# Three stages of a decoder rewritten: linear attention by pieces, feed-forward by tile, delta stage in 64-token chunks

**Profile.** One profiled execution on the slowest core, in us unless ns is written; L12 is line 12 of the kernel. 1 busy time (PEld: TensorE's weight loads), 2 busy tenths in 40 slices (PEclk: granted clock), 3 DMA queues, 4 the chain that ended last, 5 costly groups with the idle time before them and its releaser, 6 DMA issues. The chain is left out here.

```text
span 2539.1 us, 41332 instructions; the slowest of 8 cores (2378.4 to 2539.1 us)
## 1 busy us (share of the span) xinstructions
PE 1908.3 (75%) x11560; PEld 1164.1 (46%) x11560; DVE 1370.0 (54%) x2878; ACT 1080.3 (43%) x2612; POOL 847.7 (33%) x1512
## 2 busy tenths in 40 slices
PE   7999788883666567677677677868777788876784
PEld 3444344332333244445445454545555556555462
DVE  0544566775677555455546455646555566653225
ACT  1111167564666454344435344435444455542212
POOL 1111011102666504334443533544353345443000
PEclk9999899887887788788879788889888899885797
DMA  6000051100000012432221333234333232134610
GB/s 188 17 17 1 17 166 34 34 22 16 1 1 1 1 49 38 50 44 26 46 45 21 45 47 25 46 46 49 23 48 45 47 29 47 31 36 84 196 41 9
DMA packets 174445, 109.78 MB, mean 43 GB/s; under 512 B 110736, under 2 KB 153104, under 8 KB 170896
## 3 DMA queue, kind: packets, MB, share of 16 engines
q1 hardware_dynamic: 172496, 97.43, 22.5%
q10 hardware_dynamic: 1728, 9.71, 1.2%
HBM read 97.52 MB, written 9.04 MB: 42 GB/s over the span
## 5 line engine op out<-in xcount | busy, mean ns | idle before, releaser
L1439 PE MATMUL bank<-da_x_t,da_weights 128*128 128x512 f32 x1024 | 526.0, 641 | 15.6 <-issue 14.1
L1848 POOL TENSOR_SCALAR da_diff<-da_diff,da_cum 128x128 f32<-128x128 f32 x256 | 182.1, 728 | 525.8 <-DMA da_diff<-da_decay_sums 525.7
L1439 PEld LDWEIGHTS bank<-da_x_t,da_weights 128*128 128x128 f32 x1024 | 189.4, 205 | 162.7 <-issue 160.1
L1873 POOL TENSOR_TENSOR da_outer_product<-da_blocks_inv,da_blocks_in 128x126 f32<-128x126 f32 (+22 forms) x496 | 188.6, 380 | 186.2 <-DMA da_blocks_in<-da_grams 118.1
L1877 POOL TENSOR_TENSOR da_blocks_inv<-da_blocks_inv,da_outer_product 128x126 f32<-128x126 f32 (+22 forms) x496 | 192.7, 389 | 71.9 <-POOL da_outer_product L1873 1.3
L1941 DVE SCALAR_TENSOR_TENSOR da_v_feat<-bank,da_taps,da_v_feat 128x511 f32<-128x511 f32 (+2 forms) x192 | 143.2, 746 | 45.5 <-ACT da_v_feat L1676 31.3
L1941 DVE SCALAR_TENSOR_TENSOR da_k_feat<-bank,da_taps,da_k_feat 128x511 f32<-128x511 f32 (+2 forms) x192 | 143.5, 747 | 31.1 <-ACT da_k_feat L1676 16.8
L1485 PE MATMUL bank<-da_t,x_tok 32*32 32x32 f32 (+1 forms) x1536 | 74.8, 217 | 97.5 <-DVE da_t L1984 67.8
L1501 PE MATMUL bank<-da_u,da_y 32*32 32x32 f32 (+1 forms) x1536 | 82.6, 217 | 72.0 <-issue 69.1
L852 PE MATMUL bank<-w_tern,tf_xq_t 128*128 128x352 bf16 x512 | 104.3, 365 | 40.1 <-DVE tf_h L1038 40.1
L1731 ACT ACTIVATE da_rest<-bank,da_scales 128x128 f32<-128x128 f32 x192 | 62.0, 372 | 142.8 <-PE bank L1521 142.1
(11 more groups left out here) (342 smaller groups left out, 4208.0 us busy)
## 6 DMA issues: line engine op xcount, KB each, us to landing
da_weights<-qkvz_dram SPq DMA_DIRECT2D x16, 1024.0 KB, 7.0
da_diff<-da_decay_sums SPq DMA_DIRECT2D x32, 512.0 KB, 24.3
da_blocks_in<-da_grams SPq DMA_DIRECT2D x32, 256.0 KB, 4.7
raw<-gate_t_dram ACTq DMA_DIRECT2D x4, 1408.0 KB, 15.1
la_x_t<-x_t_dram SPq DMA_DIRECT2D x4, 1024.0 KB, 10.5
x_tok<-x_dram SPq DMA_DIRECT2D x1, 4096.0 KB, 30.7
xa_ctx_tok<-ctx_dram SPq DMA_DIRECT2D x16, 256.0 KB, 2.9
xa_ctx_t<-ctx_tiles_dram SPq DMA_DIRECT2D x16, 256.0 KB, 2.6
```

The costliest lines, as they stand in the source:

```text
L1439: mm = pe.matmul(project_bank[s][:, :], weights[h % 2][:, c, K + n, :], x_t[:, c, b, :], start=c == 0, stop=c == KT - 1)
L1848: did = pool.tensor_scalar(diff[i % 2][:, s, c, :], diff[i % 2][:, s, c, :], chunk_of(i, s, c, cum), 0.0, ALU.subtract, ALU.min)
L1873: pool.tensor_tensor(product, blocks_inv[:, 0:m, j:j + 1].to_broadcast(shape), blocks_in[:, j:j + 1, after].to_broadcast(shape), ALU.mult) \
```

**Old kernel.**

| what | value |
|---|---|
| time, median of 3 runs | 2518.69 us (2464.35 to 2594.48) |
| profiled execution, span of its slowest core (core 5) | 2539.1 us |
| spans of the eight cores | 2378.4 to 2539.1 us |
| mean granted TensorE clock, core 5 | 0.862 |
| TensorE matmul busy | 1908.3 us, 75% |
| VectorE busy | 1370.0 us, 54% |
| ScalarE busy | 1080.3 us, 43% |
| GpSimd busy | 847.7 us, 33% |
| instructions, all engines | 41332 |

**Task.**

```python
x = _layernorm(x + _L0_attn_ref(x, ...))     # linear attention with decay
x = _layernorm(x + _L0_xattn_ref(x, ctx, ctx))
x = _layernorm(x + _L0_ffn_ref(x, ...))      # ternary weights, 8-bit activations, below
x = _layernorm(x + _L1_attn_ref(x, ...))     # gated delta rule, below
x = _layernorm(x + _L1_xattn_ref(x, ctx, ctx, ...))
x = _layernorm(x + _L1_ffn_ref(x, ...))

# feed-forward, INTER = 1408
def activation_quant(x):
    scale = 127.0 / jnp.clip(jnp.max(jnp.abs(x), axis=-1, keepdims=True), 1e-05, None)
    return jnp.clip(jnp.round(x * scale), -128, 127) / scale
# bit_linear: rms_norm, activation_quant, matmul with ternary weights;
# gate and up in one matmul, silu(gate) * up, then bit_linear down

# delta rule, 16 heads of 128, after projections, a convolution of 4 taps and silu
def step(S, inp):
    q_t, k_t, v_t, g_t, b_t = inp
    S = S * jnp.exp(g_t)[..., None, None]
    kv_mem = jnp.einsum('bhk,bhkv->bhv', k_t, S)
    delta = (v_t - kv_mem) * b_t[..., None]
    S = S + jnp.einsum('bhk,bhv->bhkv', k_t, delta)
    o_t = jnp.einsum('bhk,bhkv->bhv', q_t, S)
    return (S, o_t)
```

**Patch.** Linear attention: the first query matmuls of the first sequence start when a quarter of the weights and of the input has arrived, instead of all of it.

Feed-forward: one tile at a time instead of two, the inner width in pieces of 512, 512 and 384 instead of four of 352, silu by ScalarE's own function instead of tanh and a product, no clip after rounding, inverse square roots by GpSimd's power, and the closing normalisation in groups of four tiles.

Delta stage: chunks of 64 tokens, the two sequences on the two halves of the partitions; the inverse joined once (32 to 64); no table of decays between tokens, since the decays inside a chunk go into per-token factors; silu by ScalarE's own function. The key norms are the diagonal of the Gram matrix. Keys of pair `it` are projected together with values of pair `it - 3`. Only the core's own 64 positions are put out, so the scan carries a state forward over chunks 0 to 3 and the queries' reach backward over chunks 7 to 4, one step of each at a time, and the two meet in the output.

```diff
...
+            def queries_by_piece():
+
+                for c in range(KT):
+                    pe.wait_ge(first_in[c], 32)
+                    for j in range(KT):
+                        mm = pe.matmul(psum[j if j else FIRST_BANK][:, :], w_q[:, c, j * P:(j + 1) * P], x_t[0][:, c, :],
+                                       start=c == 0, stop=c == KT - 1)
+                        if c == KT - 1:
+                            mm.then_inc(*(pe_did.step(f"q{j}") if j else pe_first.step("q0")))
+
...
-            def clip_input(i, s):
-                pool.wait_ge(*act_input.now(i, f"round{s}"))
-                pool.tensor_scalar(xn[s][:, :], xn[s][:, :], ROUND - 128.0, ROUND + 127.0, ALU.max, ALU.min) \
-                    .then_inc(*pool_input.step(f"clip{s}"))
...
-            def clip_product(i, s):
-                pool.wait_ge(*act_output.now(i, f"round{s}"))
-                pool.tensor_scalar(h[i % 2][s][:, :], h[i % 2][s][:, :], ROUND - 128.0, ROUND + 127.0, ALU.max, ALU.min) \
-                    .then_inc(*pool_output.step(f"clip{s}"))
...
+            def quantised_input(t):
+                pool.wait_ge(*xround_did.now(t, "did"))
+                pool.wait_ge(*xturn_did.now(t - 2, "did"))
+                pool.tensor_scalar(xq[t % 2][:, :], xn[t % 2][:, :], 1.0, -ROUND, ALU.mult, ALU.add).then_inc(*xquant_did.step("did"))
...
-            def tanh_gate(i, s, k):
-
...
-                act.wait_ge(*pe_gate.now(i, f"up{s}{k}"))
-                act.activation(tanh[k % 2][:, :], psum[k % 2 * 2][:, 0:CHUNK], ACT.Tanh,
-                               scale=col(s, HALVES[i % 2][0])).then_inc(*act_gate.step(f"tanh{s}{k}"))
...
+            def silu_gate(t, k):
+                if k == 0:
...
+                act.wait_ge(*gate_did.now(t, f"k{k}"))
+                act.activation(silu[chunk(t, k) % 2][:, 0:WIDTHS[k]], gate_bank(t, k, 0), ACT.Silu, scale=col(t, G1)) \
+                    .then_inc(*silu_did.step(f"k{k}"))
...
-            def gated_product(i, s, k):
-
-                gate, up = psum[k % 2 * 2][:, 0:CHUNK], psum[k % 2 * 2 + 1][:, 0:CHUNK]
-                dve.wait_ge(*act_gate.now(i, f"tanh{s}{k}"))
-                dve.scalar_tensor_tensor(tanh[k % 2][:, :], tanh[k % 2][:, :], 1.0, gate, ALU.add, ALU.mult) \
-                    .then_inc(*dve_gate.step(f"gated{s}{k}"))
-
-                dve.wait_ge(*act_output.now(i - 2, f"hq{s}"))
-                dve.wait_ge(*dve_gate.now(i, f"gated{s}{k}"))
-                dve.scalar_tensor_tensor(h[i % 2][s][:, k * CHUNK:(k + 1) * CHUNK], tanh[k % 2][:, :],
-                                         col(s, HALVES[i % 2][1]), up, ALU.mult, ALU.mult).then_inc(*dve_gate.step(f"h{s}{k}"))
...
+            def gated_product(t, k):
...
+                dve.wait_ge(*silu_did.now(t, f"k{k}"))
+                dve.scalar_tensor_tensor(h[t % 2][:, part(k)], silu[chunk(t, k) % 2][:, 0:WIDTHS[k]], col(t, G1),
+                                         gate_bank(t, k, 1), ALU.mult, ALU.mult).then_inc(*h_did.step(f"k{k}"))
...
 
     Z0 = 2 ** FIRST_LEVEL
     NB = P // Z0
-    BLOCKS = S * NB * S * C
-    grams = nc.dram_tensor("da_grams", (S, NB, S * C, Z0, Z0), F32, kind="Internal").ap()
-    inverses = nc.dram_tensor("da_inverses", (S, NB, S * C, Z0, Z0), F32, kind="Internal").ap()
-
-    sums_dram = nc.dram_tensor("da_decay_sums", (TILES, H, P), F32, kind="Internal").ap()
...
-                def rows_of(i):
-
-                    h, b = at(i, 0)
-                    sp.wait_ge(*dve_scores.now(i - 2, "p_t"))
-                    sp.wait_ge(rows_in, 32 + 16 * i)
-                    sp.dma_start(diff[i % 2][:, :, :, :].rearrange("p s c n -> p (s c) n"),
-                                 sums_dram[b * C:(b + S) * C, h, :].partition_broadcast(P)).then_inc(rows_in, 16)
...
+                def gram(i):
+
+                    for s in range(S):
+                        pe.wait_ge(*act_keys.now(i, f"silu_{s}"))
+                    pe.wait_ge(*dve_product.now(i - SOLVED - 1, "forward"))
+                    for c in range(Q8):
+                        for s in range(S):
+                            mm = pe.matmul(gram_bank[rows(s), chunk(c)], keys(i, s, c), keys(i, s, c), start=True, stop=True)
+                    mm.then_inc(*pe_gram.step("gram"))
...
-                def off_left(i, s, l):
...
-                        pe.wait_ge(*dve_invert[s].now(i, "u5"))
-                    for left, right in pairs_of(l):
-                        for c in range(C):
-                            mm = pe.matmul(out[right, c * z:(c + 1) * z], n_t(i, s)[left, c, right], t_[left, s, c, 0:z],
-                                           start=True, stop=True)
-                    mm.then_inc(*pe_invert[s].step(f"yt{l}"))
...
+                def blocks_left(i):
...
+                    for c in range(Q8):
+                        for s in range(S):
+                            mm = pe.matmul(left_blocks[low(s), c, :], n_both[i % GRAMS][high(s), c, 0:Z0], t_[high(s), c, :], start=True, stop=True)
+                    mm.then_inc(*pe_blocks.step("left"))
...
+                def blocks_new(i):
...
+                        for s in range(S):
+                            mm = pe.matmul(new_blocks[high(s), c, :], a_t[low(s), c, :], u_both[i % 2][low(s), c, 0:Z0], start=True, stop=True)
+                    mm.then_inc(*pe_blocks.step("new"))
...
-                def weigh(i, s, c):
...
+                    pe.wait_ge(*dve_own.now(i, "p"))
+                    pe.wait_ge(*act_blocks.now(i, "new"))
+                    for s in range(S):
...
+                def products_forward(i):
...
+                    for c in range(4):
+                        for s in range(S):
+                            mm = pe.matmul(product_bank[rows(s), c * P:(c + 1) * P], u_both[i % 2][rows(s), c, :],
+                                           k_tok[i % TOKENS][rows(s), c, :], start=True, stop=True)
+                    mm.then_inc(*pe_product.step("forward"))
...
+                def products_backward(i):
...
+                    for c in range(3):
+                        for s in range(S):
+                            mm = pe.matmul(backward_out[s][:, c, :], k_tok[i % TOKENS][rows(s), 4 + c, :],
+                                           u_both[i % 2][rows(s), 4 + c, :], start=True, stop=True)
+                    mm.then_inc(*pe_product.step("backward"))
...
+                def grow(i, c):
 
                     if c:
-                        pe.wait_ge(*dve_scan[s].now(i, f"rhs{c}"))
+                        pe.wait_ge(*dve_scan.now(i, f"back{LAST - c}"))
+                        pe.wait_ge(*act_scan.now(i, f"out{LAST - c}"))
                     else:
-                        pe.wait_ge(*dve_invert[s].now(i, "u_decay"))
-                        pe.wait_ge(*act_turn[s].now(i, "v_tok"))
-                        pe.wait_ge(*act_scan[s].now(i - 1, "delta"))
-                    pe.matmul(second[s], inverse(i, s)[:, c, :], rhs[s][:, :] if c else v_tok[i % VALUES][:, s, 0, :],
-                              start=True, stop=True).then_inc(*pe_scan[s].step(f"w{c}"))
-
-                def grow(i, s, c):
-
-                    pe.wait_ge(*act_scan[s].now(i, f"rest{c}"))
-                    pe.matmul(first[s], k_tok[i % TOKENS][:, s, c, :], rest[s][:, :], start=True, stop=True) \
-                        .then_inc(*pe_scan[s].step(f"grow{c}"))
-
-                def recall(i, s, c):
-
-                    pe.wait_ge(*dve_scan[s].now(i, f"state{c - 1}"))
-                    pe.matmul(first[s], keys(i, s, c), state[s][:, :], start=True, stop=True) \
-                        .then_inc(*pe_scan[s].step(f"state_k{c}"))
+                        pe.wait_ge(*act_turn_v.now(i, "v0"))
+                        pe.wait_ge(*dve_product.now(i, "forward"))
+                        pe.wait_ge(*act_product.now(i, "backward"))
+                        pe.wait_ge(*dve_output.now(i - 1, "o"))
+                    for s in range(S):
+                        pe.matmul(grown[s], forward[rows(s), c, :], rhs[rows(s), :] if c else v_tok[i % VALUES][rows(s), 0, :],
+                                  start=True, stop=True)
+                    for s in range(S):
+                        mm = pe.matmul(reached[s], k_tok[i % TOKENS][rows(s), LAST - c, :], (b_back if c else y_own)[rows(s), :],
+                                       start=True, stop=True)
+                    mm.then_inc(*pe_scan.step(f"grow{c}"))
+
+                def recall(i, c):
+
+                    pe.wait_ge(*dve_scan.now(i, f"reach{LAST + 1 - c}"))
+                    for s in range(S):
+                        pe.matmul(recalled[rows(s), :], keys(i, s, c), state[:, s, :], start=True, stop=True)
+                    for s in range(S):
+                        mm = pe.matmul(looked[rows(s), :], backward[:, s, 3 - c, :], reach[:, s, :], start=True, stop=True)
+                    mm.then_inc(*pe_scan.step(f"recall{c}"))
 
                 def outputs(i):
 
```

(159 more changed lines are left out.)

1522 lines of the change are left out of this document (737 added, 785 removed).

**Forecast.** The prediction took TensorE alone, about 33 us a pair, to bound the delta stage; 2519 - 190 (gaps) - 60 (feed-forward) - 5 (linear attention) = 2264, shaded to 2255 us, range 2110 to 2400.

**Outcome.** The kernel now needs 16.4% less time.

| | before | after |
|---|---|---|
| time, median (all runs) | 2500.44 us (2464.35 to 2594.48, 4 runs) | 2104.55 us (2068.52 to 2182.46, 4 runs) |
| profiled execution, span of its slowest core | 2539.1 us (core 5) | 2066.9 us (core 6) |
| spans of the eight cores | 2378.4 to 2539.1 us | 2039.3 to 2066.9 us |
| stages up to the delta stage's first projection | 911.9 us | 839.2 us |
| delta stage, first projection to the output stage's first matmul | 1466 us | 1050 us |

The ratio of the times is 0.836, 95% interval 0.823 to 0.849: faster. Some executions of every kernel here have one die (cores 0 to 3, or 4 to 7) at a lower clock and are some per cent longer; the medians hold them and the ratio leaves them out, so further down the lowest runs are set against each other, and of the two profiles that caught such an execution cores 0 to 3 decide.

A forecast was written before the change was run, and what follows sets the result against it.

The forecast's parts named there:

- The delta stage decides: Whole kernel: the delta stage, 42.1 us a pair for 32 pairs, holds most of the gain; faster by over 2% 0.87.
- A pair takes 42.1 us, and TensorE alone will bound it afterwards: Delta stage: 42.1 us a pair before; afterwards TensorE about 33 us, VectorE 21, ScalarE 13, so only TensorE's gaps can be won.
- The prediction's way to 2590 us: Delta stage's new scan: seven serial TensorE-VectorE hand-overs at 6.5 us each make a pair 46 us; slower by over 2% 0.06.
- TensorE keeps about 33 us a pair: Delta stage: 224 small matmul records a pair for 196, but most 64 or 32 wide, so TensorE's work stays about 33 us.
- Gaps of 9 us a pair, of which 6 go: 190 us: Delta stage: TensorE's idle gaps are 9 us a pair; 6 of them go over 32 pairs, 190 us.
- The feed-forward stage gives 60 us, by the clip and half of the gate products: Feed-forward stage: without GpSimd's clip and half the gate products a tile falls from 16.3 to 12.5 us, 60 us in all.
- Linear attention gives perhaps 5 us: Linear attention: starting its first matmuls by pieces gives perhaps 5 us.

**Why the prediction was right in its direction and 150 us too high.**

**The main cause.** Before the change every pair of the delta stage began with a DMA that copied 4 KB of decay sums to each of 128 partitions in pieces of 512 bytes. While such a broadcast was in flight (24.3 us from issue to landing) TensorE stopped again and again for 2 to 15 us without waiting for any operand: 211.9 of its 357 us of idle time in the stage, on the slowest core. The change no longer has the table, hence no broadcast, and these stalls are 0.7 us. With the later broadcasts alone left out of the kernel before, the stage on the slowest core fell from 1470 to 1262 us and the kernel from 2538.87 to 2333.92 us (lowest runs), with the work of VectorE, ScalarE and GpSimd the same; with a broadcast of the same size added to the kernel after, it rose from 2068.52 to 2139.18 us (lowest runs, on two chips) and the stalls came back.

The stage's 416 us, by runs that took it apart:

| taken away | stage, slowest core | gain | stage on the eight cores |
|---|---|---|---|
| kernel before | 1470 us | | 1282 to 1466 us |
| later broadcasts | 1262 us | 208 us | 1241 to 1260 us |
| GpSimd's passes and ScalarE's exponentials of the table | 1138 us | 124 us | 1135 to 1136 us |
| the rest: 64-token chunks, one join of the inverse, scan from both ends, silu | 1052 us | 86 us | 1047 to 1053 us |

The stage on the slowest core is a window of the profile around it; the last column goes from the stage's first projection to the output stage's first matmul. The slowest core sets the kernel's time, and there the broadcasts are half of the gain. By the mean of the eight cores the three terms are 114, 116 and 85 us: the stalls took between 46 and 212 us on the cores of one execution of the kernel before.

How the broadcast stops TensorE can be read from the traces. TensorE's instructions come by a DMA queue of their own, in packets of 16 KB, over the same 16 DMA engines. Around one stall of 10.55 us, which ended at 1713.61 us, none of these packets started between 1674.12 and 1711.37 us, the last 24 us of that under a broadcast, and TensorE went on 1.3 us after the next had arrived; in the stage of the kernel after they come 14 us apart. All 127 stalls of over 2 us on the eight cores of before end 1.1 to 1.75 us after such a packet, and so do the 78 of the kernel after with a broadcast added. So TensorE had run out of instructions. What stays open is what holds the packets back: that they stand behind the small pieces of the broadcast on the DMA engines fits, but no run isolates it; it is argued, not shown. The Trainium skill ("Runtime: NRT & Kernel Launch", Instruction fetch mechanics) has each engine's sequencer fetch its instructions by a DMA queue of its own in 16 KiB blocks and calls the cost of crossing into the next block "mostly hidden". The trace agrees on the 16 KB packets of TensorE; the cost is hidden in the kernel after (0.7 us of such idle time) and not beside the broadcast (211.9 us).

Point by point:

- **The delta stage decides; faster, with 0.87.** Right: the stage gave 416 us of the 472 between the two profiled spans.
- **A pair takes 42.1 us, and TensorE alone will bound it afterwards.** The bound is right: TensorE is busy 97% in the steady stretches, at full clock, and one fewer accumulation step in each projection makes the delta stage 29 us shorter. But the bound is a close one: that cut took about 3.9 us a pair off TensorE and the pair fell by 0.9, as waits for VectorE and ScalarE came in its place. The prediction's way to 2590 us was a serial chain of hand-overs in the new scan of 46 us a pair. It can't be longer than 27.8 us, since the pair came down to that.
- **TensorE keeps about 33 us a pair.** This step failed, and by size it is the larger miss: no gain was forecast here, and TensorE's busy time in the stage fell by 150 us, from 1113 to 963 us. Two things were missed. The 33 us had been read at 0.88 to 0.91 of the clock, as if they were the work's own; with the broadcasts left out the same matmuls took 1070 us, and with the rest of the table gone too 1031 us, at a clock of 0.85, 0.90 and 0.94. That is 82 us. And the count of records (more of them after) hid that the new ones are cheaper: set against the kernel before without its table, the joins of the inverse went from 172.0 to 45.5 us and the gram products from 67.6 to 36.9 us, together 157 us, partly given back by the new products of inverse and keys. Net 68 us, 1031 to 963.
- **Gaps of 9 us a pair, of which 6 go: 190 us.** This step failed too, and its reason was wrong. The gaps had been read in 200 us where they come to 8.8 us a pair; over the stage they were 357 us, 11 us a pair, and 268 us went, 8.4 us a pair: 78 us more than forecast. The prediction listed the broadcast as a waiting of GpSimd, 73.5 us in 200. That the same broadcast stopped TensorE, so that most of the gaps were no hand-overs at all, was in the trace, as idle time that "issue" ended (in those 200 us, 35 of 42 us), and was not read. That the gaps would mostly go was right; that they went with the broadcast was not in the forecast.
- **The feed-forward stage gives 60 us, by the clip and half of the gate products.** Right in size: 64 us. From one tile's second rounding to the next it is 12.5 us, as forecast, and by the clip of the same product it was 15.3 us before, where 16.3 had been taken; so the tiles' rate gives about 45 us of the 64, and the rest lies at the stage's ends. No run took the clip or the gate products away alone. In the kernel that kept the old feed-forward and linear attention the two together cost 57 us.
- **Linear attention gives perhaps 5 us.** The next stage starts 6 us sooner on the slowest cores, in line with it, but within the spread of the cores.

The sum: 190 us were forecast for the delta stage, all of them gaps; it gave 268 us of gaps and 150 us of TensorE's busy time. That is 228 us more than forecast for the stage. The medians gained 396 us and not the 472 of the two profiled executions, since before's profile is 39 us above its median and after's 38 us below. Against the 264 us that were forecast (2519 less 2255) that is 132 us more, and the other 18 of the 150 us are the time of before: the forecast started from 2519, and it came out at 2500.44. The time lies 5 us under the low end of the range, 2110.

**What to carry to other kernels.**

Before TensorE's busy time is taken as a floor, split its idle time by what ended it, and set apart the part that no wait ended: where that part is large (here 212 of 357 us) and the cores differ (here by 161 us for equal work), look at what the DMA queues were carrying at those moments. Here a broadcast of many small pieces cost TensorE more than its reader waited, because TensorE's instructions came late while it was in flight; per-token factors in place of the table took it away. Whether the same bytes in large pieces would have done, no run tried. And busy time read at a clock of 0.85 to 0.9 is not the work's own: here it shrank by 7%, from 1113 to 1031 us, for the same matmuls, when the table was taken away. Last, look at all cores before a difference of the slowest one is explained: 17 us at the end of this kernel were the matter of two cores of one execution.

**What the runs showed of the hardware that was not expected.**

- TensorE stalls of 2 to 15 us in the middle of runs of ready matmuls while a 512 KB broadcast in 512-byte pieces is in flight, 25 of them in the stage of one core, and back again (12 on one core, up to 17 us) in a kernel that has no other use for the transfer.
- TensorE's instructions come in DMA packets of 16 KB, one for 257 instructions. Of 252 that came while a broadcast was in flight, 240 came in its last 5.3 us, and every stall of over 2 us ended 1.1 to 1.75 us after one.
- The same broadcast takes 16.0 to 24.8 us by the median on different cores of one execution, beside 5.2 to 7.1 us for 1 MB of weights; the cores where it takes 21.8 us or more have 153 to 212 us of such stalls in the stage, the others 46 to 92 us.
- Eight cores that do the same work finished 161 us apart with the broadcasts, 22 us apart without them.
- Behind a delta stage with TensorE 97% busy at a granted clock of 1.00, two cores ran the output stage at 0.66 to 0.77 and took 178 us, while six cores with the same load took 161 to 162 us.
